# Wide causal attention: each float32 product as three float32r products of split operands, with new orders on every engine

### What is the reference?

```python
h = layernorm(x)                          # [1024, 256]
for head in range(16):
    q, k, v = h @ Wq[head], h @ Wk[head], h @ Wv[head]      # [1024, 128] each
    s = where(causal, q @ k.T / sqrt(128), -inf)
    x = x + softmax(s) @ v @ Wo[head]     # [1024, 256]
```

### Which lines change?

The layer's products become three float32r products each, but for head 0's queries and keys. Both parts of `q`, `k`, `v`, `probsT` and `outT` are made from PSUM: ACT writes the high part, and then DVE the low one (PSUM less the high part). The weights are split by GpSimd, from SBUF (`part`); `hT` is split by ACT and DVE ahead of the first head. Values are made for two heads at once, 256 columns wide, four uses for a pair of heads. `Wo` is loaded head by head. `probs` lie in `core.h`, `probsT` has one buffer and not two, so that a head's first two rows wait for the last head's `add_values`. The uses of shared PSUM go over three banks (the third is the upper half of the even rows' score pair, which those rows, at most 512 wide, don't use). Each row is turned about two rows late, and the lists of PE, ACT and DVE are written out anew.

```diff
+FIRST_MADE = ("q0", "k0", "q1", "k1", "v0", "v1", "v2", "v3")
+
+SHARED_ORDER = (("make", 1, 0), ("make", 1, 1), ("sum", -1, 0), ("sum", -1, 1), ("y", -1, 0), ("make", 1, 2),
+          ("y", -1, 1), ("y", -1, 2), ("y", -1, 3), ("make", 1, 3), ("make", 1, 4), ("make", 1, 5))
...
+        w, wv = [w0, w1], [wv0, st.sb("wv1", [P, DC, 2 * P])]
+        wo = [st.sb(f"wo{n}", [P, D]) for n in range(2)]
+        hT_parts = [st.sb(f"hT_part{i}", [P, DC, TOK], F32R) for i in range(2)]
+        w_parts = [[st.sb(f"w_part{n}_{i}", [P, DC, 2 * P], F32R) for i in range(2)] for n in range(2)]
+        wv_parts = [[st.sb(f"wv_part{n}_{i}", [P, DC, 2 * P], F32R) for i in range(2)] for n in range(2)]
+        wo_parts = [[st.sb(f"wo_part{n}_{i}", [P, D], F32R) for i in range(2)] for n in range(2)]
+        q, k = ([[st.sb(f"{s}{n}_{i}", [P, TOK], F32R) for i in range(2)] for n in range(2)] for s in "qk")
+        v = [[st.sb(f"v{n}_{i}", [P, NT, 2 * P], F32R) for i in range(2)] for n in range(2)]
+        probs = [core.h[:, 4 * n:4 * n + 4, :].rearrange("p t d -> p (t d)") for n in range(2)]
+        probsT = [[st.sb(f"probsT{half}_{i}", [P, 4 * half + 4, HALF], F32R) for i in range(2)] for half in range(2)]
+        outT = [[st.sb(f"outT{half}_{i}", [P, HALF], F32R) for i in range(2)] for half in range(2)]
         negmax = st.sb("negmax", [P, NT])
         row_sum, inverse = [[st.sb(f"{n}{e}", [P, NT]) for e in range(2)] for n in ("row_sum", "inverse")]
         begun = core.entered.begun
         scores_pairs, turn_pair = [st.pair(), st.pair()], st.pair()
...
         def shared_bank(kind, h, n):
             if kind == "make" and h == 0 and n in (2, 3):
                 return ps_turn[n - 2]
-            return ps_shared[place[kind, h, n] % 2]
+            return ps_shared[place[kind, h, n] % 3]
...
+            for h in range(heads):
+                if h >= 2:
+                    sp.wait_ge(wo_parted, h - 1)
+                sp.dma_start(wo[h % 2][:], core.dram[f"{name}_wo"][:, h, :]).then_inc(wo_in[h % 2], 16)
...
+                    else:
+                        sp.wait_ge(w_parted, h)
+                    sp.dma_start(w[h % 2][:], core.dram[f"{name}_w"][h + 2]).then_inc(w_in[h % 2], 16)
...
+            def part(whole, parts, done):
+                high, low = parts
+                nc.gpsimd.tensor_copy(high[:], whole[:]).then_inc(part_high, 1)
+                split[0] += 1
+                pool.wait_ge(part_high, split[0])
+                nc.gpsimd.tensor_tensor(low[:], whole[:], high[:], ALU.subtract).then_inc(done, 1)
...
+            part_values(0)
+            part_heads(1)
+            for h in range(heads):
+                if h % 2 == 0 and h // 2 + 1 < NG:
+                    part_values(h // 2 + 1)
+                if h + 2 < heads:
+                    part_heads(h + 2)
+                part_output(h)
...
+                if kind == "v":
+                    j, r = values_of(h, n)
+                    pe.wait_ge(hT_low, 2 * DC)
+                    pe.wait_ge(wv_parted, j + 1)
+                    for e in range(2):
+                        t = 2 * r + e
+                        pairs = []
+                        for c in range(DC):
+                            pairs += products([part[:, c, t * P:(t + 1) * P] for part in hT_parts],
+                                              [part[:, c, :] for part in wv_parts[j % 2]])
+                        last = multiply_parts(nc, to[:, e * D:(e + 1) * D], pairs, start=True, stop=True)
+                else:
+                    half, at = int(FIRST_MADE[n][1]), "qk".index(kind) * P
+                    tokens = slice(half * HALF, (half + 1) * HALF)
+                    pairs = []
                     for c in range(DC):
-                        last = nc.tensor.matmul(to[:, i * P:(i + 1) * P], hT[:, c, t * P:(t + 1) * P],
-                                                w[h % 2][:, c, 2 * P:], start=(c == 0), stop=(c == DC - 1))
+                        if h == 0:
+                            pairs += [(w[0][:, c, at:at + P], hT[:, c, tokens])]
+                        else:
+                            pairs += products([part[:, c, at:at + P] for part in w_parts[h % 2]],
+                                              [part[:, c, tokens] for part in hT_parts])
+                    if h:
+                        pe.wait_ge(w_parted, h)
+                    last = multiply_parts(nc, to[:], pairs, start=True, stop=True)
                 last.then_inc(made, 1)
...
-                    pe.wait_ge(kept, h * NM + 4)
+                    pe.wait_ge(kept, makes[h, 3] + 1)
                 if h * NT + i >= 2:
                     pe.wait_ge(exped, h * NT + i - 1)
                 for a in range(0, width(i), HALF):
                     b = min(a + HALF, width(i))
-                    nc.tensor.matmul(ps_scores[i % 2][:, a:b], q[h % 2][:, t * P:(t + 1) * P], k[h % 2][:, a:b],
-                                     start=True, stop=b < width(i))
+                    multiply_parts(nc, ps_scores[i % 2][:, a:b],
+                                   products([part[:, t * P:(t + 1) * P] for part in q[h % 2]],
+                                            [part[:, a:b] for part in k[h % 2]]),
+                                   start=True, stop=b < width(i))
                 nc.tensor.matmul(ps_scores[i % 2][:, t * P:(t + 1) * P], core.ident_bf[:], core.causal[:],
...
                 for kt in range(tiles):
                     at = max(kt - 4 * half, 0) * P
-                    last = nc.tensor.matmul(to[:, at:], v[h % 2][:, kt, :], probsT[h % 2][half][:, kt, at:],
-                                            start=(kt == 0), stop=(kt == tiles - 1))
+                    last = multiply_parts(nc, to[:, at:],
+                                          products([part[:, kt, h % 2 * P:(h % 2 + 1) * P] for part in v[h // 2 % 2]],
...
             for p in range(heads):
-                for s in range(NT):
-                    score(p, s)
-                    for kind, h, n in beside(p, s):
-                        if kind == "make":
-                            make(h, n)
-                        elif kind == "sum":
-                            add_values(h, n)
-                        else:
-                            project(h, n)
-                    if s or p:
-                        turn(p - (s == 0), (s - 1) % NT)
-            turn(heads - 1, NT - 1)
+                score(p, 0)
+                make_ahead(p + 1, 0)
+                turn(p - 1, 6)
+                score(p, 1)
+                turn(p - 1, 7)
+                make_ahead(p + 1, 1)
+                add_values(p - 1, 0)
+                score(p, 2)
+                turn(p, 0)
+                add_values(p - 1, 1)
+                project(p - 1, 0)
+                turn(p, 1)
+                score(p, 3)
+                make_ahead(p + 1, 2)
+                score(p, 4)
+                project(p - 1, 1)
+                project(p - 1, 2)
+                turn(p, 2)
+                score(p, 5)
+                project(p - 1, 3)
+                turn(p, 3)
+                make_ahead(p + 1, 3)
+                make_ahead(p + 1, 4)
+                turn(p, 4)
+                score(p, 6)
+                score(p, 7)
+                turn(p, 5)
+                make_ahead(p + 1, 5)
+            turn(heads - 1, 6)
...
+                               ).then_inc(first_high, 1)
+                if width(i) > HALF:
+                    act.wait_ge(second_turned, (h * NT + i + 1) // 2)
+                    tiles = width(i) // P - 4
+                    nc.scalar.copy(probsT[1][0][:, 4:4 + tiles, tokens],
+                                   ps_turn[1][:, 0:tiles * P].rearrange("p (k t) -> p k t", k=tiles)
+                                   ).then_inc(second_high, 1)
...
+                nc.scalar.copy(outT[half][0][:], shared_bank("sum", h, half)[:]).then_inc(out_high, 1)
...
             for p in range(heads):
-                for s in range(NT):
-                    exp(p, s)
-                    for kind, h, n in beside(p, s):
-                        if kind == "make":
-                            keep_made(h, n)
-                    if s or p:
-                        keep_first(p - (s == 0), (s - 1) % NT)
-            keep_first(heads - 1, NT - 1)
+                keep_ahead(p, 5)
+                keep_ahead(p + 1, 0)
+                keep_turned(p - 1, 7)
+                exp(p, 0)
+                keep_ahead(p + 1, 1)
+                keep_turned(p, 0)
+                keep_out(p - 1, 0)
+                exp(p, 1)
+                keep_out(p - 1, 1)
+                keep_turned(p, 1)
+                exp(p, 2)
+                keep_ahead(p + 1, 2)
+                exp(p, 3)
+                keep_turned(p, 2)
+                keep_turned(p, 3)
+                exp(p, 4)
+                exp(p, 5)
+                keep_turned(p, 4)
+                keep_ahead(p + 1, 3)
+                exp(p, 6)
```

(69 more changed lines are left out.)

235 lines of the change are left out of this document (153 added, 82 removed).

### What does the profiler show before the change?

One profiled execution on the slowest core, in us unless ns is written; L12 is line 12 of the kernel. 1 busy time (PEld: TensorE's weight loads), 2 busy tenths in 40 slices (PEclk: granted clock), 3 DMA queues, 4 the chain that ended last, 5 costly groups with the idle time before them and its releaser, 6 DMA issues. The chain is left out here.

```text
span 2939.2 us, 44166 instructions
## 1 busy us (share of the span) xinstructions
PE 2789.6 (95%) x16121; PEld 1865.1 (63%) x16121; DVE 1611.8 (55%) x3495; ACT 1325.1 (45%) x2711; POOL 613.7 (21%) x737
## 2 busy tenths in 40 slices
PE   7989998999999998999999999999999999989979
PEld 4454475644676886887666666676676767754545
DVE  7758545677446766764333333454333332478587
ACT  3745634546443333334433433444343433336576
POOL 2021002030012331432000000023333331130185
PEclk9999999999999999999999999999999999999989
DMA  3021010030103421531000000010000000121031
GB/s 99 22 62 55 3 50 28 1 85 6 53 12 90 126 82 39 151 111 50 11 17 11 12 11 24 1 34 17 11 17 11 17 35 13 40 55 35 13 98 55
DMA packets 69377, 122.17 MB, mean 42 GB/s; under 512 B 15790, under 2 KB 44816, under 8 KB 68896
## 3 DMA queue, kind: packets, MB, share of 16 engines
q1 hardware_dynamic: 67564, 118.04, 13.5%
q10 hardware_dynamic: 1600, 1.31, 0.3%
HBM read 92.21 MB, written 1.54 MB: 32 GB/s over the span
## 5 line engine op out<-in xcount | busy, mean ns | idle before, releaser
L236 POOL TENSOR_TENSOR scale<-scale,powers 128x1 f32<-128x1 f32 (+1 forms) x98 | 57.4, 586 | 1370.4 <-DVE scale L217 1370.4
L130 PE MATMUL psum<-L1f_hT_part,L1f_wide 128*128 128x512 f32 x1104 | 270.8, 395 | 8.4 <-DVE L1f_inner L2566 5.9
L130 PEld LDWEIGHTS psum<-L1f_hT_part,L1f_wide 128*128 128x128 f32 x1104 | 202.6, 189 | 53.0 <-DVE L1f_inner L2566 10.4
L1702 ACT ACTIVATE L2b_tanh<-psum,L2b_inverse 128x512 f32<-128x512 f32 x192 | 110.6, 579 | 269.7 <-PE psum L1650 268.3
L1281 ACT ACTIVATE L0f_weights<-psum 128x512 f32<-128x512 f32 (+2 forms) x320 | 157.0, 566 | 95.3 <-PE psum L1097 75.1
L2374 POOL TENSOR_TENSOR L1f_inner<-L1f_inner,L1f_weight 128x512 f32<-128x512 f32 x96 | 144.3, 1510 | 265.4 <-DVE L1f_inner L2566 179.7
L2139 ACT ACTIVATE L2a_probs<-psum,L2a_negmax 128x512 f32<-128x512 f32 (+7 forms) x128 | 95.0, 742 | 172.3 <-DVE L2a_negmax L2173 172.2
L1659 PEld LDWEIGHTS psum<-L2b_v,L2b_weights 128*128 128x128 f32 x1152 | 141.3, 193 | 40.2 <-issue 28.7
L130 PE MATMUL psum<-L1f_down,L1f_inner_part 128*128 128x256 f32 x1152 | 153.1, 284 | 8.3 <-DVE L1f_down L2577 4.2
L130 PEld LDWEIGHTS psum<-L1f_down,L1f_inner_part 128*128 128x128 f32 x1152 | 148.9, 191 | 15.6 <-DVE L1f_inner_part L2582 9.9
L2183 DVE COPY L2a_probsT<-psum 128x512 f32<-128x512 f32 (+1 forms) x64 | 31.4, 491 | 228.0 <-PE psum L2039 228.0
(11 more groups left out here) (555 smaller groups left out, 6267.4 us busy)
## 6 DMA issues: line engine op xcount, KB each, us to landing
L1f_w<-in_L1f_w SPq DMA_DIRECT2D x32, 384.0 KB, 3.5
L1f_weight<-combine SPq DMA_DIRECT2D x32, 384.0 KB, 4.3
L1f_weight<-combine SPq DMA_DIRECT2D x32, 256.0 KB, 4.8
scan_spread_b<-bc SPq DMA_DIRECT2D x16, 512.0 KB, 3.7
L0f_qs<-L0f_part SPq DMA_DIRECT2D x96, 64.0 KB, 2.6
experts_early<-in_L1f_w SPq DMA_DIRECT2D x16, 384.0 KB, 4.3
L2a_early<-in_L2a_w SPq DMA_DIRECT2D x16, 384.0 KB, 2.9
L2b_early<-in_L2b_w SPq DMA_DIRECT2D x16, 384.0 KB, 3.0
```

What stands on the lines that cost most here:

```text
L130: last = nc.tensor.matmul(to, stationary, moving, start=start and n == 0, stop=stop and n == len(pairs) - 1, skip_group_check=skip)
L1702: nc.scalar.activation(tanhs[u % 3][:, at:], ps_scores[u % 3][:, at:], ACT.Tanh, scale=inverse[e][:, NT + kt:NT + kt + 1]).then_inc(capped, 1)
```

### How fast was the old version?

| | us |
|---|---|
| median of 3 runs | 2940.77 (2939.55 to 2943.56) |
| the profiled execution | 2940.94 |
| its span | 2939.2 |
| wide attention in the span | about 1366.5 to 1933.9 |
| TensorE busy over the span | 2789.6 (95%) |

### What did the forecast say?

PE was taken to bound the wide attention. Its work falls 77.5 us; less 4 for stalls and 0.4, 1.4, 1.4 and 1.2 at the ends, 69 us come off 2940.94, giving 2872, range 2850 to 2905.

### What happened to the run time?

Change in run time: -2.6%.

The changed kernel takes 2865.34 us (median of 4 runs, 2865.18 to 2867.31), the kernel before 2941.05 (4 runs, 2939.55 to 2943.56): a ratio of 0.9743, 95% interval 0.9726 to 0.9760. The forecast was 2872, faster. The profiled execution took 2867.31, and its span is 2865.6.

What follows compares the result with a forecast made beforehand.

Steps and rivals of the forecast that it cites:

- PE's work is the time: Wide attention: PE is the bound and waits for nobody; its work falls by 77.5 us.
- The chain as a bound: Steady heads: score, maximum, exponential, turn, copy and subtraction chain sets the pace; 38 us a head, 2993 us; 6%.
- The period: Distance of two neighbouring steady heads: 29.6 us of PE work after 34.53, plus 0.3 us a head charged for stalls.
- some 0.4 us is lost between groups, and I keep that: Steady heads: PE's prices sum to 34.2 us against a period of 34.53; the difference was kept for the changed kernel.
- four narrow margins: Walk of one head's lists: four points with 0.2 to 0.5 us to spare; 0.3 us a head charged, 4 us.
- The prices one by one: PE's float32r passes: 0.22 us at 512 columns, 0.165 at 384, 0.128 at 256 and at 128.
- The faster rival: Passes of at most 256 columns go at 0.111 us, not 0.128; 20 us saved, 2852 us; 7%.
- The lists bite: Exponentials, low parts and adds 0.5 us later turn margins into stalls, 1.5 to 2.5 us a head; 2895 to 2910; 14%.
- GpSimd holds DVE: GpSimd's work slows DVE's low parts, DVE at 24 to 28 us a head; half the chance of The lists bite.
- The ends: Outside the steady heads, charged losses: start 0.4 us, head 0's rows 1.4, last head 1.4, tail 1.2.
- The sum: Whole kernel: 77.5 us saved less 4, 0.4, 1.4, 1.4 and 1.2 gives 69 us, so 2872.

Runs made afterwards that it cites:

- one_row_late: The changed kernel, three banks, with every row turned one row late instead of two, ScalarE's and VectorE's lists moved with it; 2916.62 us, 0.9915 of before.
- old_order_3: The changed kernel's split products and three shared banks, with the engines' lists in the order of the kernel before; 2982.73 us, 1.0138 of before.
- old_order_2: The changed kernel's split products with the lists in the order of the kernel before and two shared banks; 3043.25 us, 1.0343 of before.
- half_wait: The changed kernel, but head 0's first two uses for v wait only for the two low parts of hT they read; 2860.28 us, 0.9730 of before.
- dve_late: The changed kernel with three spare VectorE additions a head, 512 columns, both inputs in SBUF; 2869.46 us, 0.9762 of before.
- narrow_once: The changed kernel with 128-wide products of scores and values in one pass, their two correcting products left out; 2851.15 us, 0.9695 of before.
- splits_twice: The changed kernel with GpSimd doing each split of weights twice over; 2864.87 us, 0.9739 of before.
- project_fp32: The changed kernel with the output projection alone back in fp32, no split of Wo, no low part of outT; 2870.34 us, 0.9757 of before.

### Why was the prediction right, point by point?

The products, the order and the bank, from the runs above (us; the fp32 kernel with the old order and three banks wasn't tried):

| | old order, 2 banks | old, 3 | new, 2 | new, 3 |
|---|---|---|---|---|
| fp32 products | 2941 to 2943 | | 2939.3 | 2931.1 |
| split products | 3043.3 | 2982.7 | 2962.3 | 2865.3 |

- **PE's work is the time.** Right. The steady stretch is 100% PE, and PE's busy time fell by 78.2 us, where 77.5 were forecast. That these are so close is luck: in the steady stretch it fell by 481.24 - 407.5 = 73.7 for the 68.9 that the prices give, and outside it by 4.5 for 8.6, in part since passes at the lower clock count as longer busy. The mechanism is right only with both the lists and the bank: without either, the split products make the kernel 100 us slower than before, and with one of them 20 to 40 slower.
- **The chain as a bound, the rival on the other side.** It was not a remote case. Its mechanism, a turn that waits for the low part of the row before, is all that stops PE in one_row_late, and the most in old_order_3. In old_order_2, at 41.0 us a head, PE waits mainly for banks, which are freed behind that same chain; I had priced the case at 38, and left out both the banks and what the clock adds. The change avoids it by turning two rows late (one row late costs 2.9 us a head), by the rest of the new order (4.5) and by the third bank (6.9 with the new order, 4.4 with the old).
- **The period.** 29.6 and 0.3 of stalls were forecast, 29.15 measured: 0.75 * 13.98 = 10.5 us too much. The step that failed is "some 0.4 us is lost between groups, and I keep that". It was a wait for exponentials and copies, which showed in the weight loads alone, and the new lists with the bank took it away even from fp32 products (0.45). The other 0.3 us were the stalls of four narrow margins, and there were none: twelve heads have no wait of PE. My sum of the prices without the kept 0.4 is 29.2, near the measured period, but by errors that cancel, as the next point shows. DVE came to 19.8 us a head for 21.6, ACT to 15.4 for 16.5, and GpSimd to 3.6 for 2.5 to 6.
- **The prices one by one.** 512 wide, 0.213 for 0.22; 256 wide, 0.122 for 0.128; 128 wide, 0.088 for 0.128. By count (60, 60 and 12 passes a head, those of 384 left as priced) that is some 1.3 us a head less than I priced, and the sum was still right, so something else cost more. The starts of PE's matmuls over the twelve heads, summed by form, say what. The sixty 512-wide passes take 14.6 us a head, 0.244 each with the changes from and to other groups in it, where I had 13.2; the 36 turns and 8 masks take 3.7, where I had 4.8 and the kernel before has 4.4. So it is the changes between groups at the wide passes that cost more, and the turns and masks cost less. At a group's edge the division between two forms is rough. The Trainium skill's weight load of 107 ns ("TensorE: Matmul & The Clock Gate", LDWEIGHTS) is met by neither form: the 256-wide one stays above it, and the 128-wide one is below.
- **The faster rival** had its mechanism for half: narrow passes are cheap, 256-wide ones hardly. **The lists bite:** no; even 2.5 us of more work on VectorE gives 0.26.
- **GpSimd holds DVE.** Not where VectorE reads PSUM: 681 ns with GpSimd's work doubled. But the four subtractions of `hT`, both inputs in SBUF, took 1362 ns on average beside GpSimd's splits (a group of the same form took 681 in the earlier trace rows). Here the rule of the Trainium skill ("SBUF — State Buffer", SBUF: two separate sides), which the prediction quoted as touching only those four, agrees. I quoted it and didn't put it into the sum.
- **The ends.** Of the 77.5 us of work saved, 13.98 * 4.93 = 68.9 lie in the steady stretch and 8.6 at the ends, against which 0.4, 1.4, 1.4 and 1.2 us were charged: a net gain of 4.2. The net was about 0. The start is the term mis-sized: 1.92 us of idle for 0.4, as the subtractions were held, and 1.4 more as the next 48 passes ran at a clock of 0.87. half_wait had 2.3 us of it back, 0.8 of them idle time. In the last head the idle ahead of the final turns can bring the clock down, to 0.56 for 3 us in this profile: 1.1 us that no term had, and that not every execution pays.
- **The sum.** 69 forecast, 75 in the stage: 10.5 more in the steady heads, 4 less at the ends. Two errors of opposite sign; the median came out 6.7 us below the forecast. That it came out so near is in part luck.

### What carries over to other kernels?

Cheaper products on the engine that bounds a kernel bring their gain only if the neighbours' lists are written for the new period: here the same matmuls cost 3043 or 2865 us, by the order of the lists and one PSUM bank. Before a small loss "between groups" is kept in a sum, look at the waits of the weight loads, since a busy PE can hide them. And where PE goes idle for a microsecond or two, look at the granted clock behind it: here the matmuls that followed cost up to 1.4 us more after a wait of 1.9.

### What did the runs show of the hardware?

- The lower clock often followed idle stretches that are short, and not always. Over 13.1 us from just before the stage's first product the granted clock was 0.87 in the kernel after and in dve_late, narrow_once, splits_twice, project_fp32 and one_row_late, all with 1.9 us of idle ahead of the 48 passes; it was 1.00 in old_order_3 with the same 1.91, and in half_wait with 1.13. The last head's 1.27 and 0.73 us lowered the clock in some executions and not in others. In old_order_2, waits of 0.6 to 2.1 us several times a head gave 0.93 over nine heads, with groups of passes at half the pace. one_row_late, idle for 7.5% of its time, stayed at 1.00; old_order_3, idle for 13.7%, had 0.97.
- A float32r pass costs 0.213 us at 512 columns, 0.122 at 256 and, as the difference of two kernels, 0.088 at 128; an fp32 one costs 0.43, 0.213 and 0.111. So within a group the split pays 26% at 512 and 14% at 256, and at 128, by these figures, three passes (0.26) cost more than the fp32 product (0.22). With the changes between groups in it a 512-wide pass takes 0.244 in the kernel after.
- A subtraction of VectorE that reads PSUM and SBUF lasted 681 ns for 512 columns with GpSimd's work as it is and doubled; with both inputs in SBUF it lasted 1362 beside GpSimd's splits.
